# A graph-network layer on one core: VectorE's second one-hot tile moved in front of the two long products, and the weight buffers released at the sum

## The chip, the cores and the metric

The kernel is one launch on one core of a Trainium2 chip. The metric is the device time of the launch in microseconds, median of several runs. Engines are named as in the profile: PE is TensorE's matmul, PEld its weight load, DVE is VectorE, ACT is ScalarE, POOL is GpSimd, SP is SyncE.

## What is computed

`x` is 12500 nodes by 160 features in fp32 (64 scalars and 32 vectors of 3). Each of 200000 edges reads the row of its source node, weighs it by a small network of the edge's ten length features and by four edge attributes, and is added to its destination's row. The edges come sorted by destination. Cut to what matters here:

```python
weight = silu(edge_length_embedded @ W_fc1) @ W_fc2        # 192 per edge
gs, gv = x1s[edge_src], x1v[edge_src]                      # gathered rows, 64 and 32x3
mid0a = w0 * gs * e_s
mid0b = w3 * (einsum('euc,ec->eu', gv, e_v) / sqrt(3))     # a dot product over c
mid1a = w1[:, :, None] * gs[:, :, None] * e_v[:, None, :]
mid1b = w2[:, :, None] * gv * e_s[:, :, None]
agg = segment_sum(concatenate(...), edge_dst) / 4          # 384 per node
```

A layer norm and a linear map before it make `x1`, and two small linear maps and a residual after it make the output.

## The kernel before

A first stage (to about 125 us) norms all nodes, writes the mapped rows `x1` to a table in DRAM and finds from the destinations, on the chip, in which tile of edges each window of 128 nodes ends. Then comes the loop. Edges go in tiles of 128, two tiles are a pair, four tiles a quad, two quads (four pairs) a body; there are 196 bodies, so 784 pairs and 1568 tiles. The order on each engine is written out by hand and held together by counting semaphores: `take` (line 222) waits until a count is there and takes it away.

For one pair `n` the work is this:

- **POOL** (L407) issues two indirect DMAs, one a tile, each gathering 128 rows of `x1` by the indices in `idx` (in SBUF) into the ring `G` of four pairs. It needs a `g_free` for each pair.
- **PE** maps the length features (L848, and L866 into `bank_b`), three pairs ahead of its sums.
- **ACT** (`scale`, L480) makes the weights `wts` of the pair by eight activations out of `bank_b`, each with one attribute as its scale; `wts` is a ring of four pairs, and each pair needs a `wts_free`. ACT starts with four of them (`BP`, line 468).
- **DVE** multiplies. Its `dot` is the product of the gathered vectors with three weights (192 columns), `prod` the other products: one of 192 columns, two of 256 (one a tile), and the sum of `dot` over c. It also makes the one-hot tiles `hot` (128 edges by 128 nodes of the window), of the *next* pair, by comparing `iota_f` with `rel`. Then it gives `prod_ready`.
- **PE** (L906, `tile_sum`) adds the pair into `bank_c`: three products with the one-hot tile a tile. It gives `prod_free` after a pair's first tile.

Where a window of nodes ends, each engine does some extra work: DVE `carried` (L694) and `output` (L703 to L710), PE `carry` and `mix` (L906 with `hotx`, L923), ACT the copy of the sums and the store.

DVE has two forms of a pair. The first 84 bodies (`EARLY`, pairs 0 to 335) run `spread_pair` (L738 to L752), the others `pair` (L760 to L773), in which both one-hot tiles are one instruction at the end. In `spread_pair` the order is: wait for the two gathers and the weights, `dot` (L738), wait for `prod_free`, first one-hot tile (L727), product of 192 (L741), wait that `dot` is written, sum (L746), two products of 256 (L749, the second gives `wts_free`), second one-hot tile (L727, gives `prod_ready`). The first one-hot tile gives `g_free` for the pair before, and `last_rows_free` gives the last one when the loop goes over to `pair`.

Of the kernel before, what the change touches and what calls it, by code (L numbers as in the profile page):

```python
# [8 lines left out]
ALU = mybir.AluOpType  # L9
ACT = mybir.ActivationFunctionType  # L10
AX = mybir.AxisListType
# [19 lines left out]
BT = BQ * QT  # L31
BP = BT // 2
# [23 lines left out]
def gnn_kernel(nc, x, dst_u, dst_t, src_q, attr_q, len_T, nv, wn_in, w, out):  # L56
# [7 lines left out]
    with ctx:  # L64
# [3 lines left out]
        def sem(name):  # L68
            return ctx.enter_context(nc.semaphore(name))
# [135 lines left out]
        wts_free = sem("wts_free")  # L205
        dot_done = sem("dot_done")
        prod_ready = sem("prod_ready")
# [12 lines left out]
        def take(eng, s, n=1):  # L220

            eng.wait_ge(s, n).then_inc(s, -n)  # L222
# [3 lines left out]
        def passes(eng):  # L226

            eng.wait_ge(row_loaded, 16)
            return eng.value_load(row[0:1, 2 * QUADS:2 * QUADS + 1], min_val=1, max_val=NB)

        def quads(eng, table, quad, between, early=None, turn=None):

            reps = passes(eng)
            words = [eng.alloc_register(f"quad_word{s}") for s in range(BQ)]
            win = eng.alloc_register("window")
            eng.reg_mov(win, 0)

            def enter():  # L240
                eng.reg_add(win, win, 1)
                return eng.snap(win, min_val=1, max_val=NB - 1)

            def window():
                return eng.snap(win, min_val=0, max_val=NB - 1)

            def body(g, one):
                for s in range(BQ):

                    def fetch():  # L250
                        eng.reg_load(words[(s + 1) % BQ],
                                     row[0:1, bass.ds(g * BQ + (table * QUADS + s + 1), 1)])

                    one(s, g, eng.snap(words[s]), enter, window, fetch)

            with eng.Fori(0, reps) as rep:
                eng.reg_load(words[0], row[0:1, table * QUADS:table * QUADS + 1])
                with eng.If(rep > 0):
                    between(enter)
                    eng.nop()  # L260
                loops = [(0, BODIES, quad)] if early is None else [(0, EARLY, early), (EARLY, BODIES, quad)]
                for first, end, one in loops:
                    if first:
                        turn()
                    eng.addr_align(BLOCK, max_nops=4)
                    with eng.Fori(first, end) as g:
                        body(g, one)
# [145 lines left out]
        def _(act):  # L413
# [52 lines left out]
            nc.scalar.activation(fold[96:128, 0:192], bank_o[96:128, 0:192], ACT.Copy)  # L466
            nc.scalar.activation(fold[:, 192:448], bank_o[:, 192:448], ACT.Copy).then_inc(fold_done, 1)

            act.sem_inc(wts_free, BP)
            act.sem_inc(out_stored, 16)  # L470
            act.sem_inc(xw_loaded, 16)

# [52 lines left out]
            late = act.alloc_register("late_windows")  # L525
# [15 lines left out]
                if s == 0:  # L541
                    act.reg_mov(late, 0)

            quads(act, 1, quad, lambda enter: act.reg_mov(late, 1))
            act.drain().then_inc(attr_free, 1)
            act.drain().then_inc(b_free, 1)
            for k in range(NB, NB + 4):
# [11 lines left out]
        def _(dve):  # L559
# [155 lines left out]
            def entered(k, col, window):  # L715
                carried(col, window)
                with dve.If(k > 2):
                    output((k - 3).with_bounds(min_val=0, max_val=NB - 1),
                           dve.snap((k + 1) & 1).with_bounds(min_val=0, max_val=1))
                    dve.nop()  # L720

            def make_hot(n, cols):
                return nc.vector.tensor_tensor(hot[:, n], iota_f[:].unsqueeze(1).to_broadcast([P, 2, P]),  # L723
                                               rel[:, cols].unsqueeze(2).to_broadcast([P, 2, P]), ALU.is_equal)

            def make_hot_tile(n, j, col):
                return nc.vector.tensor_scalar(hot[:, n, j, :], iota_f[:], rel[:, col], None, ALU.is_equal)  # L727

            def spread_pair(s, h, g, round_):


                n = s * 2 + h
                ahead = (n + 1) % BP
                for j in range(2):
                    dve.wait_ge(gathered[n * 2 + j], round_)
                take(dve, wts_ready)
                gv = G[:, n, :, S:D].rearrange("p j (c u) -> p j c u", c=3)
                nc.vector.tensor_tensor(dot[:, h], gv, wts[:, n, :, 1:4, S:MID], ALU.mult).then_inc(dot_done, 1)  # L738
                take(dve, prod_free)
                make_hot_tile(ahead, 0, bass.ds(g * BT + (n * 2 + 2), 1)).then_inc(g_free, 1)  # L740
                op = nc.vector.tensor_tensor(prod[:, n, :, 1:4, S:MID], gv,  # L741
                                             wts[:, n, :, 0:1, S:MID].to_broadcast([P, 2, 3, V]), ALU.mult)
                if h:
                    op.then_inc(idx_free, 1)
                take(dve, dot_done)
                nc.vector.tensor_reduce(prod[:, n, :, 0, S:MID], dot[:, h].rearrange("p j c u -> p j u c"),  # L746
                                        AX.X, ALU.add)
                for j in range(2):
                    op = nc.vector.tensor_tensor(prod[:, n, j, :, 0:S], wts[:, n, j, :, 0:S],  # L749
                                                 G[:, n, j, 0:S].unsqueeze(1).to_broadcast([P, 4, S]), ALU.mult)  # L750
                op.then_inc(wts_free, 1)
                make_hot_tile(ahead, 1, bass.ds(g * BT + (n * 2 + 3), 1)).then_inc(prod_ready, 1)  # L752

            def pair(s, h, g, round_):
                n = s * 2 + h
# [35 lines left out]
            def between(enter):  # L791
                nc.vector.tensor_scalar(rel[:], rel[:], -float(P), None, ALU.add)
                dve.drain()
                make_hot(0, slice(0, 2))
                entered(enter(), slice(TILES - 1, TILES), slice(NB, NB + 1))
# [6 lines left out]
            def spread_quad(*a):  # L802
                quad_of(spread_pair, *a)

            def last_rows_free():
                dve.drain().then_inc(g_free, 1)

            quads(dve, 0, quad, between, spread_quad, last_rows_free)
            for k in range(NB, NB + 3):
                output(k - 3, (k - 3) % 2)  # L810
# [253 lines left out]
```

## Time and profile before

| | us |
|---|---|
| median of 3 runs | 2202.16 (2200.36 to 2205.4) |
| the profiled execution, its own time | 2213.03 |
| span of the profiled execution | 2211.2 |
| busy in the span: PE, PEld | 2134.7, 1948.1 |
| busy: DVE, ACT, POOL | 1764.7, 1817.2, 1595.0 |
| first `dot` (L738), first `dot` of `pair` (L760) | 126, 1013 |

The profiled execution is one run with the profiler on. Every row of its trace is one instruction or a merged group of them, with start, duration and the engine's idle time before it. The busy share of an engine says how much it works, not that the others wait for it. The stage from 126 to 1013 us is the one in which `spread_pair` runs.

### The profile page before, as it was taken

How to read it: one execution, taken by the hardware profiler on the slowest of the kernel's cores; microseconds unless marked ns; L12 is line 12 of the kernel's file. 1: busy time of each engine (PE TensorE's matmuls, PEld its weight loads, DVE VectorE, ACT ScalarE, POOL GpSimd, SP SyncE). 2: the span in 40 equal slices, each digit the busy share in tenths (PEclk: the TensorE clock that was granted, in tenths of full speed). 3: DMA queues.
4: the chain of work that ended last, by engine and by line, in shares of the span. 5: the costliest groups of instructions: out<-in, count | busy, mean ns of one | idle time of the engine just before them, and what ended most of it. 6: DMA issues, size and time to landing. Idle time of an engine off the chain costs nothing. (4 is left out here: it accounts for less than half of the span.)

```text
span 2211.2 us, 78585 instructions
## 1 busy us (share of the span) xinstructions
PE 2134.7 (97%) x16209; PEld 1948.1 (88%) x16210; DVE 1764.7 (80%) x5847; ACT 1817.2 (82%) x6982; POOL 1595.0 (72%) x1595
## 2 busy tenths in 40 slices
PE   7989999999999999999999999999999999999998
PEld 7977788888888888888898898998999999999998
DVE  8857777777878777887788788878788888888887
ACT  5877788888888887888888888887888888888886
POOL 1057777777777777777777777777777777777775
PEclk9989999999999999999999999999999999999999
DMA  6522222222223222333333333333333333333333
GB/s 187 163 61 67 66 71 68 71 71 72 73 70 75 71 72 72 74 74 75 77 74 77 77 78 76 77 79 75 80 79 81 79 79 79 78 84 83 83 81 68
DMA packets 252615, 176.77 MB, mean 80 GB/s; under 512 B 147565, under 2 KB 223062, under 8 KB 252590
## 3 DMA queue, kind: packets, MB, share of 16 engines
q0 software_dynamic: 75792, 129.45, 22.1%
q1 hardware_dynamic: 147936, 30.87, 7.1%
q10 hardware_dynamic: 28862, 16.16, 2.5%
q8 instruction: 11, 0.18, 0.0%
q14 instruction: 14, 0.11, 0.0%
HBM read 160.24 MB, written 16.05 MB: 80 GB/s over the span
## 5 line engine op out<-in xcount | busy, mean ns | idle before, releaser
L407 POOL DMA_INDIRECT G<-x_table,idx x1568 | 1585.1, 1011 | 529.2 <-issue 360.4
L480 ACT ACTIVATE work<-bank_b,attr 128x96 f32<-128x96 f32 x6272 | 1514.1, 392 | 350.1 <-ACTq L222 330.2
L906 PEld LDWEIGHTS bank_c<-work 128*128 128x128 f32 x9408 | 1138.3, 191 | 136.8 <-issue 131.6
L906 PE MATMUL bank_c<-work 128*128 128x128 f32 x9408 | 1225.5, 279 | 26.7 <-PEq L222 22.9
L866 PE MATMUL bank_b<-wfc,hid 128*128 128x192 f32 x3148 | 652.6, 330 | 13.4 <-PEq L222 12.4
L866 PEld LDWEIGHTS bank_b<-wfc,hid 128*128 128x128 f32 x3148 | 496.1, 191 | 26.8 <-issue 22.2
L766 DVE TENSOR_TENSOR work<-work,G 128x256 f32<-128x256 f32 x896 | 338.8, 418 | 0.0
L760 DVE TENSOR_TENSOR dot<-G,work 128x192 f32<-128x192 f32 x448 | 159.4, 356 | 170.4 <-DVEq L222 150.3
L455 ACT ACTIVATE hid<-bank_a 128x512 f32<-128x512 f32 x394 | 277.2, 704 | 0.0
L738 DVE TENSOR_TENSOR dot<-G,work 128x192 f32<-128x192 f32 x336 | 120.3, 358 | 185.9 <-DVEq L222 171.7
L749 DVE TENSOR_TENSOR work<-work,G 128x256 f32<-128x256 f32 x672 | 253.0, 417 | 0.0
L848 PE MATMUL bank_a<-lens,wfc 64*128 64x256 f32 (+1 forms) x1574 | 226.1, 404 | 3.7 <-PEq L222 2.7
L727 DVE TENSOR_SCALAR work<-iota_f,rel 128x128 f32<-128x128 f32 x672 | 215.7, 321 | 12.0 <-DVEq L222 11.1
L723 DVE TENSOR_TENSOR work<-iota_f,rel 128x256 f32<-128x256 f32 x449 | 187.4, 417 | 8.0 <-DVEq L222 7.9
L848 PEld LDWEIGHTS bank_a<-lens,wfc 64*128 64x128 f32 x1574 | 137.7, 186 | 56.9 <-issue 49.1
L770 DVE TENSOR_REDUCE work<-dot 128x64 f32<-128x192 f32 x448 | 162.9, 364 | 0.0
L761 DVE TENSOR_TENSOR work<-G,work 128x192 f32<-128x192 f32 x448 | 158.4, 354 | 0.0
L746 DVE TENSOR_REDUCE work<-dot 128x64 f32<-128x192 f32 x336 | 122.7, 365 | 0.0
L741 DVE TENSOR_TENSOR work<-G,work 128x192 f32<-128x192 f32 x336 | 117.8, 351 | 0.0
L923 PE MATMUL bank_o<-fold,aggT 128*128 128x128 f32 (+1 forms) x588 | 95.6, 299 | 12.3 <-PEq L222 11.9
L923 PEld LDWEIGHTS bank_o<-fold,aggT 128*128 128x128 f32 x588 | 83.2, 190 | 20.2 <-issue 19.7
L906 PE MATMUL bank_c<-hotx,work 128*128 128x128 f32 x582 | 80.9, 275 | 0.6 <-PEq L222 0.6
(90 smaller groups left out, 754.9 us busy)
## 6 DMA issues: line engine op xcount, KB each, us to landing
G<-x_table,idx POOLq DMA_INDIRECT x1568
lens<-in_len_T SPq DMA_DIRECT2D x396, 20.0 KB
xw<-in_x ACTq DMA_DIRECT2D x98, 80.0 KB
out<-outs ACTq DMA_DIRECT2D x97, 80.0 KB
xin<-in_x SPq DMA_DIRECT2D x13, 560.0 KB, 5.8
x_table<-nodes SPq DMA_DIRECT2D x13, 560.0 KB, 3.4
idx<-in_src_q SPq DMA_DIRECT2D x396, 2.0 KB
attr<-in_attr_q SPq DMA_DIRECT2D x394, 8.0 KB
```

Source lines behind the costliest of these rows:

```text
L407: pool.indirect_dma_start(out=G[:, n, j, :], out_offset=None, in_=x1, in_offset=bass.IndirectOffsetOnAxis(ap=idx[:, s, h * 2 + j:h * 2 + j ...
L455: nc.scalar.activation(hid[:, s, :], bank_a[s][:], ACT.Silu).then_inc(hid_ready, 1)
L480: op = nc.scalar.activation(wts[:, r, j, c, :], bank_b[h][:, col:col + MID], ACT.Copy, scale=attr[:, s, 2 * h + j, c:c + 1])
L723: return nc.vector.tensor_tensor(hot[:, n], iota_f[:].unsqueeze(1).to_broadcast([P, 2, P]), rel[:, cols].unsqueeze(2).to_broadcast([P, 2, ...
L727: return nc.vector.tensor_scalar(hot[:, n, j, :], iota_f[:], rel[:, col], None, ALU.is_equal)
L749: op = nc.vector.tensor_tensor(prod[:, n, j, :, 0:S], wts[:, n, j, :, 0:S], G[:, n, j, 0:S].unsqueeze(1).to_broadcast([P, 4, S]), ALU.mult)
L766: op = nc.vector.tensor_tensor(prod[:, n, j, :, 0:S], wts[:, n, j, :, 0:S], G[:, n, j, 0:S].unsqueeze(1).to_broadcast([P, 4, S]), ALU.mult)
L770: nc.vector.tensor_reduce(prod[:, n, :, 0, S:MID], dot[:, h].rearrange("p j c u -> p j u c"), AX.X, ALU.add).then_inc(prod_ready, 1)
L848: return nc.tensor.matmul(bank_a[s][:, a:z], wfc1[h:h + HALF, :], lens[h:h + HALF, a:z], start=True, stop=True, skip_group_check=True)
L866: op = nc.tensor.matmul(bank_b[h][:, 2 * MID * j:2 * MID * (j + 1)], hid[:, s, P * (2 * h + j):P * (2 * h + j + 1)], wfc2[:], start=True, ...
L906: return nc.tensor.matmul(to, rows[:, P * c:P * (c + 1)], onto, start=fresh and c == 0, stop=True, skip_group_check=True)
L923: op = nc.tensor.matmul(to[:, :, f:f + width], aggT[:, P * c:P * (c + 1)], fold[:, at:at + 2 * width], start=c == 0, stop=True, skip_group ...
```

## The change

In `spread_pair` the second one-hot tile goes from behind the two products of 256 to behind the sum, in front of them. The last product now gives `prod_ready`. `wts_free` is no longer given by the last product for the same pair: the sum (one pair later) gives it, which says that all of the pair before has been read, and ACT starts with one count less. When the loop goes over to `pair`, a drain gives the count that is missing. `pair` itself is not touched.

```diff
-            act.sem_inc(wts_free, BP)
+            act.sem_inc(wts_free, BP - 1)
...
-            quads(act, 1, quad, lambda enter: act.reg_mov(late, 1))
+            def between(enter):
+                act.reg_mov(late, 1)
+
+                take(act, wts_free)
+
+            quads(act, 1, quad, between)
...
                 take(dve, dot_done)
                 nc.vector.tensor_reduce(prod[:, n, :, 0, S:MID], dot[:, h].rearrange("p j c u -> p j u c"),
-                                        AX.X, ALU.add)
+                                        AX.X, ALU.add).then_inc(wts_free, 1)
+                make_hot_tile(ahead, 1, bass.ds(g * BT + (n * 2 + 3), 1))
                 for j in range(2):
                     op = nc.vector.tensor_tensor(prod[:, n, j, :, 0:S], wts[:, n, j, :, 0:S],
                                                  G[:, n, j, 0:S].unsqueeze(1).to_broadcast([P, 4, S]), ALU.mult)
-                op.then_inc(wts_free, 1)
-                make_hot_tile(ahead, 1, bass.ds(g * BT + (n * 2 + 3), 1)).then_inc(prod_ready, 1)
+                op.then_inc(prod_ready, 1)
...
             def last_rows_free():
                 dve.drain().then_inc(g_free, 1)
+                dve.drain().then_inc(wts_free, 1)
```

`between` runs only where the edges are not sorted and the loop is passed more than once; with these inputs it is passed once.

In the instruction list of DVE, one pair of the first 84 bodies stood like this before (L738 is `dot`, L727 the one-hot tiles with the register step ahead of each, L741 the product of 192, L746 the sum, L749 the two products of 256):

```order
L738 TENSOR_TENSOR dot<-G,work 128x192 [waits gathered5,wts_ready,gathered4]
L727 ISA [waits prod_free]
L727 TENSOR_SCALAR work<-iota_f,rel 128x128
L741 TENSOR_TENSOR work<-G,work 128x2x3x32
L746 TENSOR_REDUCE work<-dot 128x2x32 [waits dot_done]
L749 TENSOR_TENSOR work<-work,G 128x4x64 x2
L727 ISA
L727 TENSOR_SCALAR work<-iota_f,rel 128x128
L251 ISA
```

The same pair with the change, on the same engine (the lines are now 744, 732, 747, 752 and 756):

```order
L744 TENSOR_TENSOR dot<-G,work 128x192 [waits gathered5,wts_ready,gathered4]
L732 ISA [waits prod_free]
L732 TENSOR_SCALAR work<-iota_f,rel 128x128
L747 TENSOR_TENSOR work<-G,work 128x2x3x32
L752 TENSOR_REDUCE work<-dot 128x2x32 [waits dot_done]
L732 ISA
L732 TENSOR_SCALAR work<-iota_f,rel 128x128
L756 TENSOR_TENSOR work<-work,G 128x4x64 x2
L251 ISA
```

The second one-hot tile and its register step now stand between the sum and the two long products; the same instructions with the same waits are issued, and no other engine's list changes its order.

## Rows read from the trace of the kernel before

**Rows 1.** Windows: busy us of each engine, granted clock, DMA share and GB/s
```profile
core 0: us, PE busy (x) PEld busy (x) DVE busy (x) ACT busy (x) POOL busy (x), PEclk, DMA share, GB/s
126.00:1013.00 887.00, 850.17 (x6256) 754.30 (x6256) 692.44 (x2434) 734.39 (x2881) 673.95 (x672) 0.99 0.29 71
```
**Rows 2.** Groups by line, POOL: first 84 bodies, other bodies, 300:345, 347:392
```profile
line engine op names shapes xcount | busy us, mean ns | idle before us <-releasers
L407 POOL DMA_INDIRECT G<-x_table,idx x672 | 674.9, 1004 | 251.7 <-issue 133.8 <-POOLq L222 115.6 <-DVE work L727 2.4
...
L407 POOL DMA_INDIRECT G<-x_table,idx x896 | 910.2, 1016 | 277.5 <-issue 226.6 <-POOLq L222 50.9
...
L407 POOL DMA_INDIRECT G<-x_table,idx x37 | 35.0, 947 | 11.3 <-POOLq L222 6.1 <-issue 5.2
...
L407 POOL DMA_INDIRECT G<-x_table,idx x34 | 35.0, 1030 | 10.4 <-issue 8.8 <-POOLq L222 1.5
```
**Rows 3.** Timeline, POOL then DVE, an undisturbed stretch: start us, us, instruction
```profile
307.04 0.94 POOL L407 DMA_INDIRECT G<-x_table,idx  x1 [0.30 <-issue]
309.54 0.95 POOL L407 DMA_INDIRECT G<-x_table,idx  x1 [0.30 <-issue]
310.79 0.95 POOL L407 DMA_INDIRECT G<-x_table,idx  x1 [0.30 <-POOLq L222]
309.80 0.36 DVE L738 TENSOR_TENSOR dot<-G,work 128x192 f32<-128x192 f32 x1 [0.48 <-DVEq L222]
310.08 0.45 DVE L727 TENSOR_SCALAR work<-iota_f,rel 128x128 f32<-128x128 f32 x1
310.27 0.35 DVE L741 TENSOR_TENSOR work<-G,work 128x192 f32<-128x192 f32 x1
310.54 0.37 DVE L746 TENSOR_REDUCE work<-dot 128x64 f32<-128x192 f32 x1
310.83 0.75 DVE L749 TENSOR_TENSOR work<-work,G 128x256 f32<-128x256 f32 x2
311.50 0.28 DVE L727 TENSOR_SCALAR work<-iota_f,rel 128x128 f32<-128x128 f32 x1
312.31 0.36 DVE L738 TENSOR_TENSOR dot<-G,work 128x192 f32<-128x192 f32 x1 [0.52 <-DVEq L222]
```
**Rows 4.** Timeline, POOL then DVE, a stretch with longer gathers
```profile
383.24 1.09 POOL L407 DMA_INDIRECT G<-x_table,idx  x1 [0.30 <-issue]
384.64 0.95 POOL L407 DMA_INDIRECT G<-x_table,idx  x1 [0.30 <-issue]
385.89 1.13 POOL L407 DMA_INDIRECT G<-x_table,idx  x1 [0.30 <-issue]
385.78 0.75 DVE L749 TENSOR_TENSOR work<-work,G 128x256 f32<-128x256 f32 x2
387.40 0.36 DVE L738 TENSOR_TENSOR dot<-G,work 128x192 f32<-128x192 f32 x1 [0.68 <-DMA G<-x_table,idx]
```
**Rows 5.** Timeline, POOL then DVE, the longest form of a gather
```profile
496.07 1.58 POOL L407 DMA_INDIRECT G<-x_table,idx  x1 [0.30 <-issue]
496.08 0.74 DVE L749 TENSOR_TENSOR work<-work,G 128x256 f32<-128x256 f32 x2
```
**Rows 6.** Timeline, a gather that starts inside a one-hot tile
```profile
545.56 0.99 POOL L407 DMA_INDIRECT G<-x_table,idx  x1 [0.30 <-issue]
545.45 0.29 DVE L727 TENSOR_SCALAR work<-iota_f,rel 128x128 f32<-128x128 f32 x1
```
**Rows 7.** Timeline, ACT and earlier DVE sums, the undisturbed stretch
```profile
306.32 3.82 ACT L480 ACTIVATE work<-bank_b,attr 128x96 f32<-128x96 f32 x16 [0.65 <-ACTq L222]
305.51 0.37 DVE L746 TENSOR_REDUCE work<-dot 128x64 f32<-128x192 f32 x1
```
**Rows 8.** Timeline, DVE at the end of a window: first and last extra instruction
```profile
591.81 0.34 DVE L694 TENSOR_SCALAR hotx<-iota_f,dst_i,nb 128x128 f32<-128x128 f32 x1
593.29 0.28 DVE L710 TENSOR_TENSOR outs<-parts 128x96 f32 x1
```
**Rows 9.** Timeline, PE: two body starts, and a window's extra work
```profile
343.93 1.13 PE L848 MATMUL bank_a<-lens,wfc 64*128 64x256 f32 x8
353.15 1.13 PE L848 MATMUL bank_a<-lens,wfc 64*128 64x256 f32 x8
491.64 1.01 PE L923 MATMUL bank_o<-fold,aggT 128*128 128x192 f32 x6
492.49 0.83 PE L906 MATMUL bank_c<-hotx,work 128*128 128x128 f32 x6
```
**Rows 10.** One line's instructions, L694 (a window's end), 126:1013
```profile
L694 DVE TENSOR_SCALAR hotx<-iota_f,dst_i,nb x18: 335/343/508, 339.3 to 1007.8; 128x128 f32<-128x128 f32 x18
```

## The prediction

> **What bounds the kernel now.** I read the windows first, then the groups by line for POOL, then the timeline of POOL beside DVE. The windows say that PE is busy 850 of 887 us in the stage that the change touches [rows 1], which invites the answer that PE is the bound. The timeline of PE speaks against it: at its fastest it starts a body (four pairs) 9.22 us after the last [rows 9], while the stage has 84 bodies in 887 us, 10.56 each. So look for the engine that never rests. That is POOL. Its 672 gather instructions of the stage take 1004 ns in the mean [rows 2], and the gap between two is 0.30 us in every timeline row [rows 3 to 6], also where its semaphores had long been there; it is POOL's own cost. POOL thus always works or turns around. Undisturbed it starts a gather every 0.95 + 0.30 = 1.25 us, 2.50 a pair, 10.0 a body.
>
> DVE follows POOL. Its `dot` at 309.80 starts 1.82 us after the end of the gather that began at 307.04 (307.04 + 0.94), and the `dot` at 387.40 starts 1.81 us after the end of the one that began at 384.64 [rows 3, 4]. The wait is put down to the `take` in one row and to the gather in the other, but the equal distance says that it is the landing of the pair's second gather in both. DVE needs 1.98 us for a pair (309.80 to 311.78) and then stands about half a microsecond; two `dot`s are 2.51 apart [rows 3].
>
> Now the losses. In 300 to 345 us a gather takes 947 ns, in 347 to 392 us 1030 [rows 2]. Against 946 the 672 of the stage lost 674.9 - 672 x 0.946 = **39 us**, and the 896 of the other bodies 910.2 - 847.6 = 63. Where from? In the undisturbed stretch a gather starts at 310.79, 0.04 us ahead of the first long product (L749 at 310.83), during the sum. In the disturbed one a gather starts at 385.89, behind the start of L749 at 385.78, and takes 1.13 [rows 4]; at 496.07, 0.01 us ahead of L749, one takes 1.58 [rows 5]. The extra time reads as waiting for the products: the first of two ends 0.42 (half of 0.75 and the overlap) after the start, at 386.20, and 385.89 + 0.18 is 386.07, about 0.12 before it; the second ends at 496.82, and 496.07 + 0.63 is 496.70, again 0.12 before. So a gather that starts inside a product of two SBUF inputs waits until 0.12 us before that product ends, and when it starts with the first of two back to back it can wait for both. A gather that starts inside a one-hot tile loses at most some 0.05 us (0.99 at 545.56, 0.11 us behind the tile's start) [rows 6], one that starts inside the sum nothing [rows 3].
>
> **Why one hit makes many.** Call d the delay of the gather that falls near L749 (the other one of a pair falls in DVE's rest, at 309.54). Measured from `dot`, it starts at 0.99 + d', with d' what the gather before it in this place lost, since DVE follows two starts behind. L749 starts at 1.03 and lets go at 1.03 + 0.42 - 0.12 = 1.33, so the next delay is 1.33 - 0.99 - d' = 0.34 - d'. Any d' between 0.04 and about 0.30 gives another hit, with a sum of neighbours near 0.34: 0.14 (1.09) and 0.18 (1.13) in rows 4 add up to 0.32. Once hit, the pattern keeps itself alive, at 0.17 a pair; the undisturbed state sits 0.04 us from the edge of it.
>
> **The change, part by part.**
> 1. The second one-hot tile goes where L749 started, at 1.03 behind `dot`; L749 starts when the tile lets the next one issue, 0.19 to 0.20 later (310.08 to 310.27 [rows 3]), at 1.23. The undisturbed gather at 0.99 now has 0.24 us of room instead of 0.04, with a sum and a one-hot tile in it that cost it 0.05 at most. With d the same step gives 1.23 + 0.30 - 0.99 - d' = 0.54 - d', and a hit needs 0.24: only delays between 0.24 and 0.30 keep themselves alive, 0.06 us wide in place of 0.26. The 1.58s need a start within a few hundredths of L749's and go as well. Of the 39 us I leave what follows the ends of windows, 18 of them in the stage [rows 10]: each takes DVE 1.76 us (591.81 to 593.57 [rows 8]), DVE then runs pairs back to back, and gathers start anywhere in them. With three quarters of the time in two-input products (0.36, 0.35 and 0.75 of 1.98) and about 0.15 us a hit, some four to five hits each are 0.6 to 0.7 us, 12 us in all. The gain is 39 - 12 = **27 us**; the bounds are 39 (all of it) and, for the other end, the losing cases below.
> 2. DVE's own time does not change: the same six kinds of instruction with the same spacing, 1.98 us a pair, and `prod_ready` comes at the same time after `dot`. Nothing for this; the cover is DVE's half microsecond of rest.
> 3. `wts_free` later. It came with the last product of the same pair, now with the sum one pair on. ACT writes the weights of the two pairs of `dot`s 309.80 and 312.31 from 306.32 on, the second half from about 308.2 [rows 7]. The new rule wants for that half the sum of the pair three before, which ended at 305.88 [rows 7]: 2.3 us to spare, more than the 1.76 of a window's end. I cost it at nothing. If the cover is gone, ACT's end (310.14) is still 2.2 us ahead of the second `dot`.
> 4. One more drain at pair 336 and one count less at the start: below 0.1 us each, once.
> 5. What is late next: POOL's 10.0 a body. PE would need 84 x 9.22 = 774 and 18 windows at 1.01 + 0.83 [rows 9], 33, together 807; POOL without delays needs 672 x 1.25 = 840. So PE does not take the gain back.
>
> The sum is 2213 - 27 = 2186 for an execution like the profiled one. The median of the runs stands 10.9 us below that one's own time, so 2202.2 - 27 = **2175**.
>
> The Trainium skill, "SBUF — State Buffer", section "Who interferes with whom", says that a DVE instruction with two SBUF inputs contends with a GpSimd instruction that reads SBUF, and that its `tensor_reduce` never does: by that rule the sum and the long products behave as rows 3 to 5 show.
>
> **The rivals.**
> *The one-hot tile is held by the gather* (slower). In rows 3 the first one-hot tile (310.08) takes 0.45, and ends with the gather at 309.54 + 0.95 + 0.04. If the second tile, now 0.04 us behind a gather's start, were held in this way and held what is behind it, L749 would start at 0.99 + 0.99 - 0.08 = 1.90 and the pair would last 2.57: 336 of them are 864, and 18 windows at 1.7, no longer absorbed, 31. That is 895 for 887, 8 us slower, **2210**. It decides as soon as the tile's end waits for the gather's. Against it: the product behind the held tile started 0.19 us after the tile's start all the same (310.27).
> The same section says that `tensor_scalar` can run in a mode that takes the shared pair, and that whichever starts first then fully blocks the other for the whole instruction; by that rule the tile would wait as in this rival. The trace agrees in part, since the tile in rows 3 is drawn out to the gather's end but the one in rows 6 is not, with 0.29.
> *The collision moves along* (slower). If delays of 0.24 to 0.30 do keep themselves alive, each pair pays 0.27, 91 us for all 336, against 39 now. It is slower once over 43% of the pairs are in that state; at 60% it is 16 us, **2218**. Against it: the width of 0.06.
> *ACT falls short of weights* (slower). Two windows close together stop DVE for 3.5 us, 1.2 more than the 2.3 to spare; at 18 windows 21 us at most, **2223**, and only if ACT's 2.2 us ahead of `dot` are used up too.
> *Half the gain.* L749 now touches the next `dot` when DVE runs back to back, without a tile between: one stretch of 1.1 us of two-input products. Windows' ends then cost twice as much, 24 us: 2202 - 15 = **2187**.
> *Nothing changes*, because delays only move between gathers: **2202**.
>
> **How the numbers follow.** Forecast 0.62 (2163 to 2180), half the gain 0.21 (2180 to 2197), nothing 0.06, held tile 0.04, moved collision 0.04, ACT 0.03. A measurement tells 0.2%, 4.4 us, from no change. Faster is 0.83, the same 0.06, slower 0.11. The range takes in the first case with its lower bound of 39 us gone (2163, less 2 for the spread of the runs) and most of the second, 2161 to 2195; it leaves out some 0.2.
>
> **What would show it.** POOL's mean in the first 84 bodies falls from 1004 to about 964 ns and the stage from 887 to about 860 us; the 896 gathers of the rest keep their 1016 within some 10 ns. In an undisturbed pair the gather starts about 0.24 us ahead of the first long product, the second one-hot tile takes 0.28 and `dot`s are 2.50 apart. Wrong would be: the second one-hot tile at 0.9 us, gathers of 1.2 and more in long rows, ACT waiting for a DVE sum, or a gap of POOL over 0.30.

## The result, and the profile after

The change makes the kernel slower: 2227.03 us (2217.3 to 2230.87, 4 runs) against 2203.36 (2200.36 to 2205.4, 4 runs), a ratio of 1.0102 with a 95% interval of 1.0064 to 1.0139. Timed again on another occasion it was 2216.53 (6 runs) against 2197.64 (23 runs), 1.0096 (1.0071 to 1.0121). The forecast was 2175 and faster; the measured time lies outside its range on the other side. (The ratios here and below are those on record for the runs taken beside each other; a quotient of two medians can differ from them by up to 0.001.)

First the part that went as forecast. In a calm pair of the profile after, POOL ahead of DVE:

```profile
309.38 0.94 POOL L407 DMA_INDIRECT G<-x_table,idx  x1 [0.30 <-POOLq L222]
...
308.45 0.36 DVE L744 TENSOR_TENSOR dot<-G,work 128x192 f32<-128x192 f32 x1 [0.52 <-DVEq L222]
308.72 0.40 DVE L732 TENSOR_SCALAR work<-iota_f,rel 128x128 f32<-128x128 f32 x1
308.92 0.35 DVE L747 TENSOR_TENSOR work<-G,work 128x192 f32<-128x192 f32 x1
309.19 0.37 DVE L752 TENSOR_REDUCE work<-dot 128x64 f32<-128x192 f32 x1
309.48 0.28 DVE L732 TENSOR_SCALAR work<-iota_f,rel 128x128 f32<-128x128 f32 x1
309.67 0.75 DVE L756 TENSOR_TENSOR work<-work,G 128x256 f32<-128x256 f32 x2
310.92 0.36 DVE L744 TENSOR_TENSOR dot<-G,work 128x192 f32<-128x192 f32 x1 [0.50 <-DVEq L222]
```

It answers to [rows 3]. The long products start 1.22 us after `dot`, the gather 0.29 us ahead of them, the second one-hot tile takes its 0.28, and DVE rests half a microsecond. The groups by line for POOL, of the profile after in the calm stretch from 150 to 415 us, in the stretch from 560 to 975, in the first 84 bodies and in the others:

```profile
L407 POOL DMA_INDIRECT G<-x_table,idx x212 | 201.3, 950 | 64.6 <-POOLq L222 35.7 <-issue 28.9
...
L407 POOL DMA_INDIRECT G<-x_table,idx x304 | 322.6, 1061 | 92.6 <-issue 64.0 <-POOLq L222 28.3 <-DVE work L732 0.3
...
L407 POOL DMA_INDIRECT G<-x_table,idx x672 | 684.8, 1019 | 253.3 <-POOLq L222 129.5 <-issue 121.9 <-DVE work L732 1.9
...
L407 POOL DMA_INDIRECT G<-x_table,idx x896 | 911.0, 1017 | 273.1 <-issue 223.4 <-POOLq L222 49.7
```

The same two stretches of the kernel before, same view:

```profile
L407 POOL DMA_INDIRECT G<-x_table,idx x203 | 204.4, 1007 | 61.9 <-issue 44.8 <-POOLq L222 17.1
...
L407 POOL DMA_INDIRECT G<-x_table,idx x315 | 319.8, 1015 | 96.0 <-issue 61.2 <-POOLq L222 34.4 <-DVE work L727 0.3
```

And again of the second profile of the same kernel (before_again, below):

```profile
L407 POOL DMA_INDIRECT G<-x_table,idx x209 | 201.4, 963 | 63.7 <-issue 32.6 <-POOLq L222 30.8 <-DVE work L727 0.3
...
L407 POOL DMA_INDIRECT G<-x_table,idx x317 | 318.2, 1004 | 97.9 <-issue 59.7 <-POOLq L222 36.0 <-DVE work L727 2.3
```

Where windows seldom end, the change takes the gather's mean from 1007 or 963 to 950 ns, nearly the undisturbed 946. Where they end about every 35 us (12 of them from 560 to 975) it goes the other way, from 1015 or 1004 to 1061. Over the first 84 bodies the loss is 684.8 - 672 x 0.946 = 49 us, not the 12 that the sum left. The other 896 gathers stay as they were (1016 before [rows 2]), and POOL's gaps stay at 0.30.

What a disturbed stretch looks like now, in the timeline of the profile after, POOL and then DVE:

```profile
1001.49 1.31 POOL L407 DMA_INDIRECT G<-x_table,idx  x1 [0.30 <-issue]
1003.11 1.11 POOL L407 DMA_INDIRECT G<-x_table,idx  x1 [0.30 <-issue]
1004.52 1.31 POOL L407 DMA_INDIRECT G<-x_table,idx  x1 [0.30 <-issue]
...
1003.04 0.36 DVE L744 TENSOR_TENSOR dot<-G,work 128x192 f32<-128x192 f32 x1 [1.06 <-DVEq L222]
...
1004.26 0.75 DVE L756 TENSOR_TENSOR work<-work,G 128x256 f32<-128x256 f32 x2
...
1006.03 0.36 DVE L744 TENSOR_TENSOR dot<-G,work 128x192 f32<-128x192 f32 x1 [1.01 <-DVEq L222]
```

Two things are new against [rows 4]. The gather at 1004.52 starts 0.26 us behind the first product, that is inside it (it ends at 1004.68), and still takes 1.31: 0.36 too long. 1004.52 + 0.36 is 1004.88, and the *second* product ends at 1005.01, 0.13 later. It did not get in at the end of the first. And the other gather of the pair, at 1003.11, now falls 0.07 us behind the start of `dot` and loses 0.16 there. Together 0.52 a pair: two `dot`s are 2.99 us apart where an undisturbed pair takes 2.50.

A second kind, in the same profile:

```profile
420.45 1.70 POOL L407 DMA_INDIRECT G<-x_table,idx  x1 [0.30 <-issue]
...
420.39 0.28 DVE L732 TENSOR_SCALAR work<-iota_f,rel 128x128 f32<-128x128 f32 x1
420.58 0.75 DVE L756 TENSOR_TENSOR work<-work,G 128x256 f32<-128x256 f32 x2
```

This gather starts inside the one-hot tile, 0.13 us ahead of the first product, and loses 0.76: it waits for the tile and for both products (they end at 421.33, 0.12 after 420.45 + 0.76).

A third kind comes where DVE runs two pairs without a rest between them, after a window's end:

```profile
941.78 1.57 POOL L407 DMA_INDIRECT G<-x_table,idx  x1 [0.30 <-issue]
...
941.51 0.75 DVE L756 TENSOR_TENSOR work<-work,G 128x256 f32<-128x256 f32 x2
942.18 0.35 DVE L744 TENSOR_TENSOR dot<-G,work 128x192 f32<-128x192 f32 x1
```

No tile stands between the last product and the next `dot` any more. The gather waits through both products and the `dot`: it loses 0.62, to 942.40, 0.13 before the `dot` ends.

All gathers of the first 84 bodies, read in the timelines of POOL and DVE, and sorted by the instruction near whose end they went on (number, us lost; only those that lost 0.03 us or more). The second profiles of the two kernels are before_again and change_again, below:

| the gather went on near the end of | before | before_again | change | change_again |
|---|---|---|---|---|
| the first long product | 64, 11 | 26, 5 | none | none |
| the second, having started in or ahead of the first | 35, 20 | 24, 14 | 64, 29 | 61, 28 |
| the `dot` behind the two | none | none | 21, 13 | 20, 12 |

So holds through both products were no rarity before either: they made half of the 39 us. What the change takes away is the way in after the first product, and it adds the wait for the `dot`. It is not only that gathers now start later in the first product. Of those that started 0.12 to 0.20 us into it, 39 of 49 got in after the first product in the two profiles of before, and none of 19 in the two of the change. Three that all started 0.15 or 0.16 us in, two of the kernel before (1.09 after the first product, 1.41 after both) and then one of the change (1.41, after both):

```profile
161.95 1.09 POOL L407 DMA_INDIRECT G<-x_table,idx  x1 [0.30 <-issue]
161.80 0.76 DVE L749 TENSOR_TENSOR work<-work,G 128x256 f32<-128x256 f32 x2
188.67 1.41 POOL L407 DMA_INDIRECT G<-x_table,idx  x1 [0.30 <-issue]
188.52 0.75 DVE L749 TENSOR_TENSOR work<-work,G 128x256 f32<-128x256 f32 x2
...
1007.51 1.41 POOL L407 DMA_INDIRECT G<-x_table,idx  x1 [0.30 <-issue]
1007.35 0.75 DVE L756 TENSOR_TENSOR work<-work,G 128x256 f32<-128x256 f32 x2
```

At the same start, what the move altered is what stands ahead of the product, the sum before and the one-hot tile now. Why that decides is open.

### The profile page after: what moved, and what is told of

Same layout as the page of the kernel before. It is cut to its first block and busy times, and to the rows that moved or that the text cites. A ratio compares the mean times of both kernels' runs of the same rounds, so it can differ in the third digit from the quotient of the medians.

```text
span 2215.5 us, 78586 instructions
## 1 busy us (share of the span) xinstructions
PE 2136.0 (96%) x16209; PEld 1949.4 (88%) x16210; DVE 1763.1 (80%) x5847; ACT 1810.3 (82%) x6982; POOL 1605.6 (72%) x1595
```

## The experiments

All ran beside the kernel before. "Lost" is POOL's busy time in the groups by line, less 0.946 us a gather, from one profiled execution: in the first 84 bodies (672 gathers) and in the rest (896). "Profiled" is that execution's own time. Where it lies far from the median, as in tile_between and gap_before (10 us below it, the fastest of 12), the lost time is not that of a usual execution.

Two theories are told apart first. The port theory: gathers are held by DVE's long products ("port" is what the two are taken to compete for), and the new order makes the holds worse. The credit theory: ACT gets its weight buffers, counted by `wts_free`, too late.

| kernel | time, before beside it | ratio (95%) | profiled | lost first, rest |
|---|---|---|---|---|
| before, first profile | 2203.36 | | 2213.03 | 39, 63 |
| before_again | 2200.22 (one run), 2198.29 | | 2200.22 | 26, 58 |
| change, first profile | 2227.03, 2203.36 | 1.0102 (1.0064 to 1.0139) | 2217.3 | 49, 63 |
| change_again | 2216.53, 2197.64 | 1.0096 (1.0071 to 1.0121) | 2216.82 | 45, 61 |
| credit_alone | 2196.59, 2197.64 | 1.0001 (0.9986 to 1.0016) | 2196.47 | 24, 65 |
| tile_between | 2197.57, 2197.64 | 1.0001 (0.9986 to 1.0015) | 2187.26 | 22, 59 |
| sum_between | 2209.57, 2197.64 | 1.0062 (1.004 to 1.0084) | 2214.21 | 41, 63 |
| one_input | 2177.48, 2198.29 | 0.9905 (0.9885 to 0.9924) | 2181.85 | 7, 62 |
| gap_change | 2185.87, 2198.29 | 0.9942 (0.9926 to 0.9957) | 2186.07 | 12, 62 |
| gap_before | 2195.66, 2198.29 | 0.9988 (0.997 to 1.0007) | 2185.6 | 17, 55 |
| two_gaps | 2182.73, 2201.69 | 0.9919 (0.9896 to 0.9943) | 2177.87 | 10, 60 |
| gaps_in_pair | 2171.57, 2201.69 | 0.9869 (0.9845 to 0.9893) | 2166.73 | 11, 31 |
| all_bodies | 2185.72, 2201.69 | 0.9933 (0.9908 to 0.9957) | 2183.39 | 13, 35 |
| gaps_all | 2166.9, 2203.19 | 0.9833 (0.9805 to 0.9861) | 2166.43 | 9, 31 |

### Is it the order or the credit?

**change_again**, no edit.

> The change once more, timed in more rounds, to see its spread. Both theories: 2217 to 2231 us, as in the first runs, 0.6 to 1.3% over the kernel before. In the profile the mean of the 672 gathers of the first 84 bodies stands over before's 1004 ns; in the stretch before the first window's end nearly none is over 1.0 us.

2216.53 us (2213.42 to 2225.57 in 6 runs; before 2190.63 to 2205.04 in 23): the slowdown stands.

**credit_alone**: of the change, only the later `wts_free` is left.

```diff
-                make_hot_tile(ahead, 1, bass.ds(g * BT + (n * 2 + 3), 1))
                 for j in range(2):
                     op = nc.vector.tensor_tensor(...)
-                op.then_inc(prod_ready, 1)
+                make_hot_tile(ahead, 1, bass.ds(g * BT + (n * 2 + 3), 1)).then_inc(prod_ready, 1)
```

> The second one-hot tile is back at the pair's end, and gives prod_ready again; wts_free stays where the change has it (with the next pair's sum, one count less at the start). Port theory (gathers held by the two long products cost the time): same as the kernel before, 2203 us within 5, since the order of reads on DVE is before's. Credit theory (ACT gets its weight buffers too late): as slow as the change, 2220 to 2230 us, with DVE's dot waiting for ACT or ACT for a DVE sum.

The ratio is 1.0001. The waits of the profile after say the same: in its first 84 bodies ACT waited for a DVE sum 2.2 us in all, and `dot` for ACT 3.5 us. The credit theory falls; the order costs the 19 us. The converse, the order with before's credit, was not tried.

**before_again**, no edit.

> The kernel before, profiled a second time. The credit-alone run, with DVE's order of before, lost 24.7 us in gathers over 0.945 us in the first 84 bodies where the first profile of before lost 40.2, and was 16 us shorter in its profiled execution. If that first profile was an unlucky execution, this one loses 20 to 30 us there and takes 2193 to 2203; if the credit itself helps, it loses about 40 again and takes 2210 or more.

It lost 26 us in the first 84 bodies, took 2200.22, and so the first profile of before, with 39 and 2213.03, was a slow execution of this kernel. In this one even a gain of all that is lost there would have been 26 us.

### What separates the products

**tile_between**: product, one-hot tile, product.

```diff
-                make_hot_tile(ahead, 1, bass.ds(g * BT + (n * 2 + 3), 1))
                 for j in range(2):
                     op = nc.vector.tensor_tensor(...)
+                    if j == 0:
+                        make_hot_tile(ahead, 1, bass.ds(g * BT + (n * 2 + 3), 1))
```

> The second one-hot tile stands between the two products of 256 instead of ahead of both; semaphores as in the change. Port theory: no gather can be held by two products in a row, the longest hold is about 0.3 us and the 1.58s are gone; 20 to 35 us faster than before, 2170 to 2185. The products start at the same place as before (1.03 after dot), so if it is the place and not the length of the run of products that counts, it stays at 2200. Credit theory: 2220 to 2230 as the change.

No gain, 2197.57: the port theory as I had put it missed. The timeline of this kernel, POOL and then DVE, shows why:

```profile
391.90 1.57 POOL L407 DMA_INDIRECT G<-x_table,idx  x1 [0.30 <-issue]
393.77 1.31 POOL L407 DMA_INDIRECT G<-x_table,idx  x1 [0.30 <-issue]
...
391.77 0.28 DVE L732 TENSOR_SCALAR work<-iota_f,rel 128x128 f32<-128x128 f32 x1
391.97 0.41 DVE L755 TENSOR_TENSOR work<-work,G 128x256 f32<-128x256 f32 x1
392.31 0.34 DVE L744 TENSOR_TENSOR dot<-G,work 128x192 f32<-128x192 f32 x1
...
393.66 0.27 DVE L732 TENSOR_SCALAR work<-iota_f,rel 128x128 f32<-128x128 f32 x1
393.86 0.41 DVE L755 TENSOR_TENSOR work<-work,G 128x256 f32<-128x256 f32 x1
```

The gather at 393.77 starts 0.11 us into the tile and loses 0.36, until 0.14 before the end of the product behind the tile (394.27); the one at 391.90 loses 0.62, through that product and the `dot` behind it (its end, 392.65, less 0.13). In the first 84 bodies all 27 gathers that started 0.03 to 0.09 us ahead of this second product, inside the tile, were held like these two, while those that started inside the first product got in at its end (33 of them, at most 0.26 lost). So here the tile is a gap on one side and a trap on the other. It is no trap everywhere: in sum_between, below, 47 of the 49 gathers that started in the second tile, at most 0.11 us ahead of the product behind it, lost at most 0.07.

**sum_between**: tile, product, sum, product.

```diff
-                take(dve, dot_done)
-                nc.vector.tensor_reduce(...).then_inc(wts_free, 1)
                 make_hot_tile(ahead, 1, bass.ds(g * BT + (n * 2 + 3), 1))
                 for j in range(2):
                     op = nc.vector.tensor_tensor(...)
+                    if j == 0:
+                        take(dve, dot_done)
+                        nc.vector.tensor_reduce(...).then_inc(wts_free, 1)
```

> The sum stands between the two products of 256, the second one-hot tile ahead of them: product of 192, tile, product, sum, product. Port theory: again no two long products in a row, but the product of 192 now has only the tile between it and the first long one, so the free place for the gather at 0.99 after dot is gone; each hold is at most 0.3 us; 10 to 35 us faster than before (2170 to 2195). If the one-hot tile hands the port straight to the product behind it, holds of 0.3 us are frequent and it is within 5 us of 2203. Credit theory: 2220 to 2230.

2209.57, slower by 0.6%. Its holds are short, as expected (nearly all at most 0.29), but there are more of them: 41 us lost, where 228 of the 672 gathers took over 1.0 us. The first long product starts 0.94 us behind `dot` (302.84 after 301.90 in a calm pair), just ahead of where the gather starts, so a hit is frequent. Length and place both count, against my statement that the length decides.

### Is it the second input, and what opens the door?

**one_input**: the two products of 256 are replaced by copies of the weights. It leaves out the multiplication by the gathered scalars, so its time is that of another computation, and only tells what the second input costs.

```diff
-                    op = nc.vector.tensor_tensor(prod[:, n, j, :, 0:S], wts[:, n, j, :, 0:S],
-                                                 G[:, n, j, 0:S].unsqueeze(1).to_broadcast([P, 4, S]), ALU.mult)
+                    op = nc.vector.tensor_reduce(prod[:, n, j, :, 0:S], wts[:, n, j, :, 0:S].unsqueeze(3),
+                                                 AX.X, ALU.add)
```

> The change's order, but the two products of 256 are replaced by sums over an axis of length one of the same weights: as many columns, one SBUF input instead of two, so the gathered scalars are not multiplied in. If the hold is by the second SBUF input: no gather of the first 84 bodies is held there any more, what is lost falls from 46 to 50 us to under 10, and the time is 2170 to 2182. If the length of DVE's run or its writes hold the gather: 45 us lost as in the change, 2217.

The groups by line of this kernel, first 84 bodies, DVE's stand-in from 127 to 975 us and POOL:

```profile
L756 DVE TENSOR_REDUCE work<-work 128x256 f32<-128x256 f32 x668 | 246.3, 410 | 0.0
...
L407 POOL DMA_INDIRECT G<-x_table,idx x672 | 642.4, 956 | 256.6 <-POOLq L222 151.4 <-issue 100.2 <-DVE work L732 4.9
```

The stand-in takes 410 ns, the product 418: DVE is as busy, in the same order, and what the gathers lose falls from 45 to 49 us to 7, the time to 2177.48. It is the second SBUF input that holds the gather, not the length of DVE's run. The stand-in also reads `G` no more, and no kernel was built that changes only that. The traces speak against it: at a window's end DVE adds two halves of `parts`, two SBUF inputs and no `G`, and a gather that starts inside is held too. In gap_change, POOL and then DVE:

```profile
480.58 1.03 POOL L407 DMA_INDIRECT G<-x_table,idx  x1 [0.30 <-issue]
...
480.53 0.28 DVE L715 TENSOR_TENSOR outs<-parts 128x96 f32 x1
```

It loses 0.08, until 0.15 before the end. In the loops of all 14 profiles, the 18 gathers that started 0.05 to 0.07 us into this addition lost 0.05 to 0.08 each. Of 1919 that started 0.03 to 0.20 us into the sum over c, with one input, none lost over 0.02.

**gap_change**: one memset of one column between the products.

```diff
                 for j in range(2):
                     op = nc.vector.tensor_tensor(...)
+                    if j == 0:
+                        nc.vector.memset(misc[:], 0.0)
```

> The change with one memset of one column between the two products of 256, which reads nothing. If a gather is handed over to the second product because that one stands right behind the first, the gather gets in at the memset: holds of 0.36 and 0.62 turn into 0.05 to 0.29, 20 to 25 us are lost in the stage and the time is 2190 to 2200. If a short instruction without an input is no gap, it stays at 2217.

2185.87, better than expected, and by the two ratios 1.5% below the change without it. The gather that comes late in the tile, in the timeline of this kernel:

```profile
419.73 1.36 POOL L407 DMA_INDIRECT G<-x_table,idx  x1 [0.30 <-issue]
...
419.66 0.28 DVE L732 TENSOR_SCALAR work<-iota_f,rel 128x128 f32<-128x128 f32 x1
419.85 0.77 DVE L756 TENSOR_TENSOR work<-work,G 128x256 f32<-128x256 f32 x2
420.22 0.06 DVE L759 MEMSET misc<- 128x1 f32 x1
```

It loses 0.41, up to the end of the first product (about 420.27, less 0.12), where its like at 420.45 in the change lost 0.76. In the whole stage 17 gathers went on near the end of the first product and none that had started in or ahead of it waited for the second. The memset takes 0.06 us and lies in DVE's rest.

**gap_before**: the same memset between the products of the kernel before.

```diff
                 for j in range(2):
                     op = nc.vector.tensor_tensor(...)
+                    if j == 0:
+                        nc.vector.memset(misc[:], 0.0)
                 op.then_inc(wts_free, 1)
```

> The kernel before with the same memset between its two products. If the memset opens a gap: no holds of 0.47 to 0.64 are left in the first 84 bodies, 5 to 12 us faster than before. If it is no gap: same as before within 3 us.

2195.66, a ratio of 0.9988 whose interval reaches 1.0007: inconclusive as a time. The lost 17 us against 26 in the one profile of each point the way of the theory, but the 17 come from the fastest of its 12 runs, and no gather in that profile took over 1.24 us. With the gap in both, the moved tile is worth 10 us (0.9942 against 0.9988, intervals apart), which fits the room of 0.24 us that the prediction had counted on.

**two_gaps**: a second memset between tile and first product.

```diff
+        spare = sb("spare", [P, 4])
...
                 make_hot_tile(ahead, 1, bass.ds(g * BT + (n * 2 + 3), 1))
+                nc.vector.memset(spare[:, 0:1], 0.0)
                 for j in range(2):
                     op = nc.vector.tensor_tensor(...)
                     if j == 0:
-                        nc.vector.memset(misc[:], 0.0)
+                        nc.vector.memset(spare[:, 1:2], 0.0)
```

> The change with two memsets of one column: one between the one-hot tile and the first product of 256, one between the two products. The run with one memset still has eight gathers that start late in the one-hot tile and wait 0.29 to 0.42 us for the product behind it. If an instruction without an input opens the port there too, these go and 10 us or less are lost in the stage, 2180 to 2186 us; if the memset only matters between two-input products, same as with one memset, 2186 within 3.

2182.73 at 0.9919 (0.9896 to 0.9943), against 0.9942 (0.9926 to 0.9957) with one: the intervals overlap, so the second memset's worth is not shown as a time. The trap's gathers are gone from its profile, where none takes over 1.15 us; 10 us are lost, in the fastest of its 6 runs.

### The rest of the loop

**gaps_in_pair**: gap_change, and three memsets in the old form of the pair.

```diff
                 nc.vector.tensor_tensor(dot[:, h], gv, ...).then_inc(dot_done, 1)
+                nc.vector.memset(spare[:, 2 + h:3 + h], 0.0)
                 op = nc.vector.tensor_tensor(prod[:, n, :, 1:4, S:MID], gv, ...)
...
                 for j in range(2):
+                    nc.vector.memset(spare[:, 4 + 2 * h + j:5 + 2 * h + j], 0.0)
                     op = nc.vector.tensor_tensor(...)
```

> The change with one memset between its products, and in the other 112 bodies a memset behind dot, behind the product of 192 and between the two products of 256. If holds by products in a row cost the second part of the loop the same way, what its 896 gathers lose falls from 60 to 65 us to 30 to 40, and the time is 2160 to 2175. PE can take a part of it back: it needs 9.22 us a body and 1.44 more a window's end, 1146 us for these 112 bodies and 79 windows, against 1190 now. If the second part is held by PE and not by the gathers, it stays at 2186.

2171.57. The rest of its gathers lose 31 us in place of 62 (groups by line, from 979.5 us):

```profile
L408 POOL DMA_INDIRECT G<-x_table,idx x896 | 879.0, 981 | 289.6 <-issue 217.8 <-POOLq L223 71.8
```

**all_bodies**: the form of gap_change in all 196 bodies (the step at the turn to `pair` moves to the loop's end).

```diff
-                loops = [(0, BODIES, quad)] if early is None else [(0, EARLY, early), (EARLY, BODIES, quad)]
+                loops = [(0, BODIES, early or quad)]
```

> spread_pair in the change's order with one memset between the products, in all 196 bodies. By the port theory what the last 896 gathers lose falls from 60 to 65 us to 25 to 35, more than with gaps in the old form, since the tile and the sum stand between products too: 2150 to 2170 us. Against it: the two one-hot tiles as two instructions cost DVE 0.13 us more a pair, and with 79 windows' ends DVE has little rest there; if that is the bound, 2186 or more.

2185.72, no better than gap_change, though the rest of its gathers lose only 35 us. The waits of this kernel from 982 to 2160 us show what came in their place:

```profile
DVE work L734 <- DVEq L222: 81.1, 90, 1.4
```

L734 is the first one-hot tile, which waits for `prod_free` from PE and stands early in this form's pair; in the old form the wait for `prod_free` is near the end. The holds are 27 us fewer than in gap_change, and POOL's idle time is 25 us more (301.5 against 276.8 in the groups by line of the rest), so the gain goes into waits. That DVE waits for PE here, and POOL for DVE, is what the list of waits on its instructions allows; an experiment on it was not made.

**gaps_all**: two_gaps and gaps_in_pair together.

> All gaps together: two memsets in the first 84 bodies (around the first product of 256) and three in the others. From the runs so far: two memsets against one were worth 3 us, the gaps in the old form 14 us; the sum is 2168 to 2172 us, 1.3 to 1.5% under the kernel before.

2166.9 (2165.91 to 2167.64) against 2203.19: 0.9833 (0.9805 to 0.9861), the fastest median and the narrowest spread of all, faster than both kernels. Against gaps_in_pair (0.9845 to 0.9893) the intervals overlap.

## Why the prediction was wrong, point by point

- *POOL bounds the loop, and the gather's landing starts `dot`.* Right in the first 84 bodies. Times moved with what the gathers lost: 45 us for 26 in the stage, and 19 us more in time.
- *A gather that starts inside a product of two SBUF inputs waits until 0.12 us before its end.* Right that such a product holds it, and shown by one_input. With a second product right behind, which of the two ends lets it in is the question that the next step got wrong.
- *The gather's room before the products grows from 0.04 to 0.24 us.* Right; the calm stretch lost almost nothing (950 against 946 ns), and with the gap in both kernels the move is worth 10 us.
- *"With d the same step gives 1.23 + 0.30 - 0.99 - d' = 0.54 - d' ... only delays between 0.24 and 0.30 keep themselves alive."* This is the step that failed. It lets the gather in at the end of the first product, 1.23 + 0.30. With the change no gather did that, in either profile: they waited for the second, or for the `dot` behind it. The step should read 1.23 + 0.75 - 0.12 - 0.99 - d' - p = 0.87 - d' - p, with p what the pair's other gather loses. At d' = 0.36 that other gather starts just behind `dot` and p is mostly 0.09 to 0.17: the next delay is 0.36 again. Of 46 gathers of the stage that lost 0.3 to 0.5 us, 40 were followed by another loss of 0.3 or more two gathers on; in before none of 6 was. The state keeps itself alive at about half a microsecond a pair, where before's cost 0.17.
- *"The 1.58s need a start within a few hundredths of L749's and go as well."* Wrong in the rows of before already: a gather 0.15 us in waited for both products (188.67), and such holds, with those that started at the product's edge, made 20 of the 39 us. They did not go, they became 29 us.
- *"Inside a one-hot tile loses at most some 0.05 us."* Wrong for the moved tile: ahead of the two long products a gather lost 0.76, and 14 such cost 10 us. Rows 6 were of the first tile, with a single product behind.
- *The size of what could be won, 39 us.* Mis-sized from one execution; the second profile had 26. The sum also took the gain off the median of the runs, which stood 10.9 us below that execution.
- *Windows' ends cost 12 us.* They were the trigger, as said, but most started a chain: 14 of 17 were followed by two or more losses of 0.3 us and over (9 and 7 of 18 in the two profiles of before), and a gather took 1061 ns where they are frequent.
- *The rivals.* "The collision moves along" named the right kind of loss; it had 0.04 because its width was taken from the failed step. That its 2218 is so near the measured 2217 to 2227 is luck: its price, 0.27 a pair, was half of the measured 0.52, and its share of 60% of the pairs much too high, 46 losses of 0.3 to 0.5 us in 336 pairs. "Half the gain" had a mechanism that came too, the products touching the next `dot`: 21 gathers and 13 us, against the 12 us more at which it was costed. The held tile did not come: the tile takes 0.28 and the pair its 1.97. ACT's credit cost nothing, as costed.

## What to carry to other kernels

When POOL issues gathers all the time and DVE multiplies two SBUF tensors beside it, the gathers' starts relative to those products set the pace; look for gathers over their undisturbed duration before moving anything on DVE. Don't put such products back to back: one memset of one column between them cost 0.06 us of DVE's rest, and the moved tile with gaps in all places made this kernel 1.7% faster. And a rule of hand-over that is read from a few rows holds only for the order and the phases which those rows contain: count all its cases in the stage first, and price the case next to them as well, here "waits for both".

## What the hardware showed that I had not expected

- With two products back to back (0.75 us), gathers that started in the first were let in after either product when the one-input sum stood ahead (1.09 and 1.41 for the same start), and only after the second, or later, when a one-hot tile stood ahead: 0 of 112 that started 0.03 to 0.31 us in, in two profiles, against 79 of 104 before.
- A one-hot tile in front of a product can keep out a gather that started up to 0.13 us ahead of that product (1.70 and 1.57 against 0.95). Of those that started at most 0.13 us ahead it did so for 9 of 10 and 4 of 8 in the two profiles of the change and for 27 of 27 in tile_between, but only for 2 of 49 in sum_between, and for none in front of the single product in the change. In one_input 3 gathers that started 0.14 or 0.15 us ahead of that single product lost 0.36, so it is not the two products behind alone. Why is open.
- A memset of one column, 0.06 us, is enough to let a gather in between two products: 17 of 17 in gap_change.
- The same kernel, at a granted clock of 0.995 and 0.994, lost 39 and 26 us to these collisions in two executions. Where timing is set by phases between two engines, one profile is not a base for a sum.
